# Attention output product as three fp32r passes of high and low parts

**Profiler page.** One profiled execution on the slowest core, in us unless ns is written; L12 is line 12 of the kernel. 1 busy time (PEld: TensorE's weight loads), 2 busy tenths in 40 slices (PEclk: granted clock), 3 DMA queues, 4 the chain that ended last, 5 costly groups with the idle time before them and its releaser, 6 DMA issues. The chain is left out here.

```text
span 2070.1 us, 34792 instructions
## 1 busy us (share of the span) xinstructions
PE 1832.6 (89%) x9955; PEld 1165.9 (56%) x9956; DVE 1246.4 (60%) x3015; ACT 844.1 (41%) x1406; POOL 685.1 (33%) x772
## 2 busy tenths in 40 slices
PE   5999989999989999999999966999999959999980
PEld 2654536545436555436555324777777748888760
DVE  7456665565665566664566538555556736665567
ACT  3255563255542454642555603222222224545441
POOL 3011134011152011160111243444545579540076
PEclk8999999999999999999999987999999979999995
DMA  6222403222404212312222033222221377654498
GB/s 245 64 61 62 106 19 97 57 58 62 108 27 108 61 39 51 98 62 72 62 62 62 22 113 142 92 97 96 97 90 64 124 267 251 217 168 151 137 364 306
DMA packets 105978, 229.61 MB, mean 111 GB/s; under 512 B 22576, under 2 KB 22576, under 8 KB 105824
## 3 DMA queue, kind: packets, MB, share of 16 engines
q1 hardware_dynamic: 89824, 175.30, 28.6%
q0 software_dynamic: 14848, 50.34, 7.1%
q10 hardware_dynamic: 1152, 2.10, 0.3%
HBM read 111.22 MB, written 66.12 MB: 86 GB/s over the span
## 5 line engine op out<-in xcount | busy, mean ns | idle before, releaser
L414 ACT ACTIVATE pr<-sc 128x1024 f32<-128x1024 f32 (+3 forms) x384 | 307.9, 811 | 245.2 <-PE sc L765 242.5
L314 POOL TENSOR_SCALAR_AFFINE_SELECT pr<-pr 128x256 f32<-128x256 f32 x256 | 105.2, 411 | 886.5 <-ACT pr L414 886.2
L785 PE MATMUL O<-pr,V 128*32 128x512 f32 (+3 forms) x3072 | 327.0, 500 | 15.3 <-ACT oD L426 15.3
L524 DVE CUSTOM_DVE_ANT_0 ring<-ring,mask 128x512 f32<-128x512 f32 (+3 forms) x512 | 242.1, 510 | 72.1 <-PE ring L740 68.9
L528 DVE TENSOR_REDUCE mx<-ring 128x1 f32<-128x512 f32 x256 | 170.9, 679 | 165.6 <-PE ring L740 163.7
L765 PEld LDWEIGHTS sc<-stk 128*128 128x128 f32 x768 | 115.0, 188 | 239.0 <-ACT pr L414 140.2
L765 PE MATMUL sc<-stk 128*128 128x512 f32 (+3 forms) x768 | 240.4, 394 | 0.9 <-ACT stk L403 0.9
L740 PE MATMUL ring<-stk 96*128 96x512 f32 (+3 forms) x768 | 205.0, 356 | 17.9 <-DMA stk<-st 6.2
L740 PEld LDWEIGHTS ring<-stk 96*128 96x128 f32 x768 | 135.3, 189 | 62.9 <-DVE mx L524 13.9
L553 DVE RECIPROCAL oD<-oD 128x128 f32<-128x128 f32 x128 | 117.5, 934 | 29.9 <-ACT oD L426 29.9
L511 DVE SCALAR_TENSOR_TENSOR st<-ring,bias,st 128x512 fp32r<-128x512 f32 x64 | 48.1, 751 | 136.3 <-ACT st L388 135.8
(11 more groups left out here) (294 smaller groups left out, 3789.0 us busy)
## 6 DMA issues: line engine op xcount, KB each, us to landing
stk<-st SPq DMA_DIRECT2D x384, 128.0 KB, 2.4
x_e<-xs SPq DMA_DIRECT2D x79, 256.0 KB, 2.7
ys<-y_e SPq DMA_DIRECT2D x79, 256.0 KB, 2.0
xt<-in_L_attn_x_dram SPq DMA_DIRECT2D x16, 512.0 KB, 6.0
st<-in_L_attn_x_dram SPq DMA_DIRECT2D x32, 256.0 KB, 2.7
x1d<-pr SPq DMA_DIRECT2D x32, 256.0 KB, 2.1
raw_e<-in_L_ffn_w_up_dram POOLq DMA_DIRECT2D x16, 512.0 KB, 4.8
raw_e<-in_L_ffn_w_down_dram POOLq DMA_DIRECT2D x16, 512.0 KB, 5.7
```

The lines of the kernel that those rows point to most:

```text
L314: nc.gpsimd.affine_select(out=t, in_=t, compare_op=ALU.is_ge, fill=0.0, base=0, pattern=[[0, 2], [1, P]], channel_multiplier=-1).then_inc( ...
L414: nc.scalar.activation(pr[:, g % PRB, :, off:], sc[g % 2][:, :, off:], ACT.Exp, scale=SCALE).then_inc(exp_done, 1)
L524: last = nc.vector.tensor_tensor_reduce(out=o, in0=o, in1=K.mask[:, CH - w:CH], scale=1.0, scalar=MASKED, op0=ALU.add, op1=ALU.max, accum_ ...
L785: last = nc.tensor.matmul(O[row:row + 32, off:], V[:, col:col + DH], pr[:, g % PRB, e, off:], start=(i == 0), stop=(i == 4 * c + 3))
```

**Starting point.**

- time before, median of 3: 2068.85 us (2067.13 to 2070.73)
- profiled execution: its own time, its span: 2071.89 us, 2070.1 us
- mean granted TensorE clock: 0.962
- TensorE busy: 1832.6 us, 89% of the span
- DVE, ScalarE, GpSimd busy: 1246.4, 844.1, 685.1 us
- fp32 output matmuls (L794): 256 records for 128 matmuls, 119.4 us busy

**Task.**

```python
h = _layernorm(x) * (1 + ca) + sa
kqv = (h @ Wqkv + bqkv).reshape(b, s, 3, 16, 32)
q, k, v = kqv[:, :, 0], kqv[:, :, 1], kqv[:, :, 2]
scores = jnp.einsum('bsnh,btnh->bnst', k, q) / math.sqrt(32)   # then masked
attn = jax.nn.softmax(scores, axis=2)
out = jnp.einsum('bnkq,bknh->bqnh', attn, v).reshape(b, s, 512)
x = x + ga * (out @ Wo + bo)                                   # Wo is 512 x 512
...
x = x + gb * ffn(_layernorm(x) * (1 + cb) + sb)
```

**Modification.** Wo is kept as a high part in SBUF; its low part is computed once, stored to DRAM, and loaded again in every batch into the half of the staging tile `st` that is free by then. The normalised attention output is split too: its high part goes into `hhi` and its low part into `oTr`, which takes the place of a buffer of the prologue. GpSimd splits the first six of the eight pieces between the causal cuts of the last three pairs; DVE splits the last two after all its reciprocals. Each output tile becomes twelve fp32r matmuls in place of four fp32 ones. For the batches after the first, the high part of the next batch's h is taken by ScalarE and no longer by DVE. In the prologue Wo is loaded after the first matmuls, split by ScalarE and DVE, and the count that lets ScalarE write `st` for the first time is given after the prologue's stores.

```diff
--- before.py
+++ after.py
@@ -61,6 +61,8 @@
     M_DUE = [min(NM, -(-NM * (s + 1) // M_STEPS)) for s in range(NST)]
     MT_AT = M_STEPS + 1
     P_AT = (0, 2, 4, 6)
+    SPLIT_AT = ((5, 2), (5, 5), (6, 0), (6, 5), (7, 5), (7, 6))
+    SPLIT_EARLY = len(SPLIT_AT)
 
     NQ = 4
     M_FROM, M_TO = 4 * NQ, 7 * NQ
@@ -130,12 +132,16 @@
         hlo = sb("hlo", [P, NT, KC, P], f32r)
         with nc.sbuf_tensor("wmod_a", [P, KC, 2 * D], f32) as wmod_a:
             pass
+        with nc.sbuf_tensor("st_f", [P, 4, S], f32) as st_f:
+            pass
         st = sb("st", [P, 4, S], f32r)
 
-        late = st[:, 0:2, :].bitcast(f32).rearrange("p a s -> p (a s)")
+        late = st_f[:, 0:2, :].rearrange("p a s -> p (a s)")
         ga_bc, gabo_bc = late[:, 0:D], late[:, D:2 * D]
         xr = late[:, 2 * D:4 * D].rearrange("p (j d) -> p j d", d=D)
         V, S_t = K.V, K.S
+        by_row = lambda two: two.rearrange("p a s -> p (a s)").rearrange("p (k d) -> p k d", k=KC)
+        wo_raw, wolo_f, wolo = by_row(st_f[:, 0:2, :]), by_row(st[:, 2:4, :].bitcast(f32)), by_row(st[:, 2:4, :])
 
         mx = sb("mx", [P, 2, NT, 2])
         negm = sb("negm", [P, NT, 2])
@@ -146,6 +152,8 @@
 
         oD = sb("oD", [P, 2, CH])
         with nc.sbuf_tensor("wmod_b", [P, KC, 2 * D], f32) as wmod_b:
+            pass
+        with nc.sbuf_tensor("oT_low", [P, KC, S], f32r) as oTr:
             pass
         oT = sb("oT", [P, KC, S])
         cT, sig, silu, bv4 = (sb(name, [P, KC, NB]) for name in ("cT", "sig", "silu", "bv4"))
@@ -172,6 +180,7 @@
             return held[-1]
 
         small_in, bias_in, wo_in, bo_in = held_sem("small_in"), held_sem("bias_in"), held_sem("wo_in"), held_sem("bo_in")
+        wohi_ready, wolo_ready, wolo_out = held_sem("wohi_ready"), held_sem("wolo_ready"), held_sem("wolo_out")
         wmod_a_in, rest_in, wraw_in = held_sem("wmod_a_in"), held_sem("rest_in"), [held_sem(f"wraw_in{k}") for k in range(KC)]
         zeroed, consts, sig_done, silu_done, bv_done = held_sem("zeroed0"), held_sem("consts0"), held_sem("sig_done"), held_sem("silu_done"), held_sem("bv_done")
         early_mm, early_ready, turned_done, mod0_ready = held_sem("early_mm"), held_sem("early_ready"), held_sem("turned_done"), held_sem("mod0_ready")
@@ -193,6 +202,7 @@
         mt_done, mt_ready = sem("mt_done"), sem("mt_ready")
         sc_done, exp_done, pv_done, tri_done = sem("sc_done"), sem("exp_done"), sem("pv_done"), sem("tri_done")
         o_copied, o_rec, o_norm = sem("o_copied"), sem("o_rec"), sem("o_norm")
+        o_high, o_split, o_high_last, o_split_last, wolo_in = (sem(n) for n in ("o_high", "o_split", "o_high_last", "o_split_last", "wolo_in"))
         w_done, u_ready, xg_ready, x1_ready = sem("w_done"), sem("u_ready"), sem("xg_ready"), sem("x1_ready")
         freed = {"hT": h_ready, "v": v_ready, "p": p_lo, "m": m_red, "mt": mt_ready, "w": u_ready}
         positions = {}
@@ -216,7 +226,7 @@
             @priming.sync
             def _(sp):
 
-                for s in (u_ready, x1_ready, w_done, pv_done, mt_done, o_copied, *x1_out, *stk_in):
+                for s in (u_ready, w_done, pv_done, mt_done, o_copied, *x1_out, *stk_in):
                     sp.sem_inc(s, PRIMED)
 
         block = ctx.enter_context(nc.Block())
@@ -254,6 +264,7 @@
                         load_rows(b + 1)
                 for s in range(NSLOT):
                     sp.wait_ge(stk_in[s], stk_count(b, s, NPAIR))
+                sp.dma_start(wolo_f, K.wolod.rearrange("k p n -> p k n")).then_inc(wolo_in, 16)
                 sp.dma_start(ga_bc[:, :], K.modd[bass.ds(b, 1), GA, :].broadcast_to([P, D])).then_inc(mod2_in, 16)
                 sp.dma_start(gabo_bc[:, :], K.modd[bass.ds(b, 1), GABO, :].broadcast_to([P, D])).then_inc(mod2_in, 16)
                 for j in range(NT):
@@ -276,18 +287,24 @@
             load_rows(0)
             for k in range(KC):
                 sp.dma_start(K.wraw[:, k, :], K.Wqkv[k * P:(k + 1) * P, :]).then_inc(wraw_in[k], 16)
-            sp.dma_start(K.wo[:, :, :], K.Wo.rearrange("(k p) n -> p k n", p=P)).then_inc(wo_in, 16)
+            sp.wait_ge(early_mm, 1)
+            sp.dma_start(wo_raw, K.Wo.rearrange("(k p) n -> p k n", p=P)).then_inc(wo_in, 16)
             for at, n in zip(pieces, PIECES):
                 sp.dma_start(at, by_piece(n)).then_inc(rest_in, 16)
             sp.dma_start(bo4, K.bo.rearrange("(a n) -> a n", a=1).broadcast_to([NB, D])).then_inc(bo_in, 16)
             sp.wait_ge(early_ready, 2)
             sp.dma_start(K.modd[:, SA, :], early[0:NB, 0, :]).then_inc(early_out, 16)
             sp.dma_start(K.modd[:, CA1, :], early[32:32 + NB, 0, :]).then_inc(early_out, 16)
+            sp.wait_ge(wolo_ready, 1)
+            sp.dma_start(K.wolod.rearrange("k p n -> p k n"), wolo_f).then_inc(wolo_out, 16)
             sp.wait_ge(rest_step, 7)
             for row, at, kind in ((0, 0, GA), (32, 0, GB), (64, 0, SB), (96, 0, CB1), (0, 4, GABO)):
                 sp.dma_start(K.modd[:, kind, :], rest[row:row + NB, at, :]).then_inc(rest_out, 16)
             sp.wait_ge(early_out, 32)
             sp.wait_ge(rest_out, 80)
+            sp.wait_ge(wolo_out, 16)
+            sp.wait_ge(bo_mm, 1)
+            sp.sem_inc(x1_ready, PRIMED)
             with sp.Fori(0, NB - 1) as b:
                 batch(b, True)
             batch(NB - 1, False)
@@ -319,6 +336,18 @@
                 pool.wait_ge(o_rec, b * 8 + n + 1)
                 t = oT[:, hg, c * CH:(c + 1) * CH]
                 nc.gpsimd.tensor_tensor(t, t, oD[:, c, :], ALU.mult).then_inc(o_norm, 1)
+
+            def high_low(b, n):
+
+                hg, c = n // 2, CHUNKS[n % 2]
+                if n == 0:
+                    pool.wait_ge(p_done, b * 16 + 16)
+                pool.wait_ge(o_norm, b * 8 + n + 1 + PRIMED)
+                t, high = oT[:, hg, c * CH:(c + 1) * CH], hhi[:, hg, (1 - c) * CH:(2 - c) * CH]
+                apart(pool)
+                nc.gpsimd.tensor_copy(high, t).then_inc(o_high, 1)
+                pool.wait_ge(o_high, b * SPLIT_EARLY + n + 1)
+                nc.gpsimd.tensor_tensor(oTr[:, hg, c * CH:(c + 1) * CH], t, high.bitcast(f32), ALU.subtract).then_inc(o_split, 1)
 
             def batch(b, more):
                 for p in range(NPAIR):
@@ -329,6 +358,8 @@
                         upper_off(b, p, s)
                         if p % 2 == 0 and p >= 2 and s in (DIAG[1], DIAG[3]):
                             normalise(b, p - 2 + DIAG.index(s) // 2)
+                        if (p, n) in SPLIT_AT:
+                            high_low(b, SPLIT_AT.index((p, n)))
                         if more and p == NPAIR - 1 and n < NT // 2:
                             ln_rstd(b + 1, NT // 2 + n)
                 normalise(b, NPAIR - 2)
@@ -438,6 +469,9 @@
                     last = nc.scalar.activation(h[:, j % 2, k, :], bank[:, k * P:(k + 1) * P], ACT.Identity,
                                                 scale=mod_t[:, 1, k:k + 1], bias=mod_t[:, 0, k:k + 1])
                 last.then_inc(h_ready, 1)
+                if not (isinstance(f, int) and f == 0):
+                    act.wait_ge(h_ready, f * NT + j + 1)
+                    nc.scalar.activation(hhi[:, :, j * P:(j + 1) * P], h[:, j % 2, :, :], ACT.Copy).then_inc(hhi_ready, 1)
 
             def batch(b, more):
                 for j in range(AHEAD_V):
@@ -471,6 +505,8 @@
                 act.wait_ge(wraw_in[k], 16)
                 nc.scalar.activation(K.whi[:, k, :], K.wraw[:, k, :], ACT.Copy).then_inc(w_hi_act, 1)
             act.wait_ge(bias_in, 16)
+            act.wait_ge(wo_in, 16)
+            nc.scalar.activation(K.wohi[:, :, :], wo_raw, ACT.Copy).then_inc(wohi_ready, 1)
             act.wait_ge(rest_mm, 1)
             for i in range(2):
                 nc.scalar.activation(rest[32 * i:32 * i + NB, 1, :], sc[1][32 * i:32 * i + NB, 0, :], ACT.Abs, scale=2.0).then_inc(mag_done, 1)
@@ -497,8 +533,6 @@
                                         ALU.subtract, ALU.mult).then_inc(xn_ready, 1)
 
             def split(f, j):
-                dve.wait_ge(h_ready, f * NT + j + 1)
-                nc.vector.tensor_copy(hhi[:, :, j * P:(j + 1) * P], h[:, j % 2, :, :]).then_inc(hhi_ready, 1)
                 dve.wait_ge(hhi_ready, f * NT + j + 1)
                 nc.vector.tensor_tensor(hlo[:, j, :, :], h[:, j % 2, :, :], hhi[:, :, j * P:(j + 1) * P].bitcast(f32),
                                         ALU.subtract).then_inc(hlo_ready, 1)
@@ -583,6 +617,13 @@
                     layer_norm(b + 1)
                 for n in (NPAIR - 2, NPAIR - 1):
                     o_recip(b, n, range(RPC))
+                for z, n in enumerate((NPAIR - 2, NPAIR - 1)):
+                    hg, c = n // 2, CHUNKS[n % 2]
+                    dve.wait_ge(o_norm, b * 8 + n + 1 + PRIMED)
+                    t, high = oT[:, hg, c * CH:(c + 1) * CH], hhi[:, hg, (1 - c) * CH:(2 - c) * CH]
+                    nc.vector.tensor_copy(high, t).then_inc(o_high_last, 1)
```

(20 more changed lines are left out.)

**Estimate beforehand.** TensorE was taken to bound the output stage. Losses of 5.7 us (three batches), 2.9 (last batch, net), 4 (clock) and 3 (prologue) sum to 15.6, shaded to 14: 2083 us, range 2073 to 2093; slower 0.82.

**Effect.** Change in run time: +0.42%.

The changed kernel takes 2077.21 us (median of 13 runs, 2071.72 to 2082.86) against 2068.5 us for the kernel before (13 runs beside them). The ratio is 1.0042, 95% interval 1.0032 to 1.0053: slower by 8.7 us. (One point of the description of the change needs a word more: `oTr`, called `oT_low` in the profile, lies at the same addresses as `oT`, so the low part of the output overwrites the output in place.)

The account below looks back on a forecast made before the run.

Parts of the forecast that it names:

- The gain of the passes: Output product: twelve fp32r passes take about 2.98 us a tile against 3.60 for fp32, 0.62 us less, 5.0 us a batch.
- The start: First output tile of each batch waits for DVE's split of the seventh piece behind the eighth's reciprocals: 6.9 us later.
- GpSimd's splits: GpSimd's six early splits of the attention output fall mostly into its idle time: 0 to 2 us.
- The lowered clock: A gap of seven us before the output stage may lower TensorE's granted clock: 1 us a batch, 4 in all.
- The prologue: Subtraction for Wo's low part, and ScalarE's first write of the staging tile waiting for the stores: 3 us lost.
- The other side: Late start costs only 3 us a batch, 2 us a batch are won, prologue hides its part: 2061 us; faster 0.07.

**Why the prediction was right, and where its terms were off.**

The forecast was slower, 2083 us in a range of 2073 to 2093; the changed kernel took 2077.2 us, 8.7 more than before, where 14 had been forecast. (Differences in this part are taken from the kernels' ratios to the kernel before, which took 2068.5 us beside the changed kernel and 2070.6 beside the others.) The main cause is the one it named: in each of the four batches the first output tile waits for DVE to split a piece of the output, the seventh of eight, that GpSimd has finished 3.8 us before, because DVE's program has the reciprocals of the eighth first. TensorE stood idle in front of the output product for 26.8 us in four batches, 6.2 before. With that split moved ahead of the reciprocals and nothing else changed, the kernel took 2064.4 us, 15.7 us less than the changed one and 7.0 less than the kernel before.

- **The gain of the passes** was forecast at 0.62 us a tile, from 3.60 us for four fp32 matmuls and 0.24 us from one fp32r pass to the next. With the fp32 product put back and all splits kept, the kernel took 2098.1 us, so the passes return 20.3 us, 0.63 us for each of 32 tiles. The size comes out, but a part of it is another thing: the lowered clock behind the gap costs the first tile of a batch 3.2 us with fp32 and 2.5 us with fp32r, and without that the gain is nearer 0.55 us a tile (an estimate).
- **The start** was forecast 6.9 us late in each batch; it was 6.0 to 6.3 late, 24.5 us in all. DVE's copy and subtraction took 2.03 us (312.06 to 314.09), not 2.3. The forecast counted the whole delay as DVE's. But in three of the four batches TensorE first waited 1.2 us for GpSimd's last causal cut, which GpSimd's two splits at the end of the last pair had pushed back. In the first batch this wait made DVE's reciprocals no later than before (308.76, before 309.08): the kernel before ran its last weighted sums there at a granted clock of 0.62 (304 to 308) and the changed one at 1.00. DVE's part is the 4.7 us by which moving the split shortened the way from the last weighted sum to the first output tile (7.1 to 2.4 us).
- **GpSimd's splits** were said to fall mostly into idle time, 0 to 2 us for the whole run. For four of the six no new wait of TensorE shows in the trace; the last two are the exception, with 3.5 us of waiting for the causal cut. Moved earlier, they gave back 3.1 us, known to some 3 us.
- **The lowered clock** was an estimate of 1 us a batch, 4 in all, on top of what the kernel before loses. With TensorE kept busy through the gap by matmuls that nobody reads, the kernel took 2070.1 us, so the clock costs 8.7 us in the changed kernel, 2.2 a batch. The kernel before pays a part of this too: in its second, third and fourth batch a gap of 1.9 to 2.0 us stood in front of the stage, its clock was 0.57 from 604 to 608, and the first tile of the third batch took 5.37 us instead of 3.60. That is some 1.8 us in each of three batches, and the extra loss is some 3.4 us (an estimate: 8.7 less 5.3), near the forecast. Only its first stage ran at full clock from its start, and there the changed kernel wins least, 2.4 us against 3.8 to 4.9. Rows of the kernel before, two stretches of TensorE and a line of its timeline:

```profile
304.00:308.00 4.00, 3.77 (x34) 0.62 0.00 0
...
604.00:608.00 4.00, 4.00 (x7) 0.57 0.00 0
```
```profile
900.50 5.37 PE L794 MATMUL ring<-wo_sb,oT 128*128 128x512 f32 x8 [1.92 <-POOL oT L321]
```

- **The prologue** was forecast to cost 3 us, and that is the step that failed outright. ScalarE's first write of the staging tile did come 2.4 us later (56.16, 53.76 before), but it then took two in a row where it had waited 2.1 us for each tile of TensorE, and TensorE's next values began at 61.84, before at 61.95. Nothing was lost. ScalarE's first write in the kernel before and after:

```profile
53.76 0.69 ACT L388 ACTIVATE st<-ring,bias 128x512 fp32r<-128x512 f32 x1 [2.21 <-PE ring L731]
```
```profile
56.16 1.27 ACT L419 ACTIVATE st<-ring,bias 128x512 fp32r<-128x512 f32 x2 [4.73 <-SPq L307]
```

- **The other side** was said to be a start only 3 us late and 2061 us. With DVE's split of the seventh piece moved ahead of the reciprocals of the eighth, the starts came 1.3 to 2.6 us later than in the kernel before, 7.1 us in four batches, and the time was 2064.4 us. So that way was real, and one order of two loops away.

The sum of 15.6 us was too high by the prologue's 3 us, by 3.1 us in the starts (27.6 forecast, 24.5 measured), and by little else: in the four stages together the traces show 15.2 us won, where the forecast had 15 after the clock (three times 5 and once 4 us, less 4). How much of the 15.2 comes from ScalarE taking the high part of the next batch's h in place of DVE is not shown; no run changed that alone.

The rows on the clock go with the Trainium skill, page "TensorE: Matmul & The Clock Gate", section "Part 1: The HAM clock gate": it gives 1.2 and 2.4 GHz as the two levels and 426.7 ns from one matmul of 512 columns to the next at the lower one. This trace agrees there, 0.43 us at a granted clock of 0.50. For the higher one the page gives 215.7 ns; here an fp32r pass took 0.23 us, and the measurement decides.

DVE's own times depended on GpSimd. The same copy took 0.36 us where it began 0.17 us ahead of GpSimd's multiplication and 1.49 us behind GpSimd's addition to the staging tile, and the same subtraction took 1.63 us beside GpSimd's multiplication and 0.69 us alone. So 0.9 us of the first tile's wait stem from GpSimd in this way, and they went as well when the split was moved: copy and subtraction then took 1.15 us (309.48 to 310.63). In the changed kernel's first batch:

```profile
313.50 1.71 POOL L370 TENSOR_TENSOR st_f<-st_f 128x512 f32<-128x512 f32 x1
314.01 1.49 DVE L624 CAST hhi<-oT 128x512 fp32r<-128x512 f32 x1
...
315.54 0.69 DVE L626 TENSOR_TENSOR oT_low<-oT,hhi 128x512 fp32r<-128x512 f32 x1
```

The Trainium skill, page "SBUF — State Buffer", section "SBUF: two separate sides", says that the two engines share a pair of ports as an exclusive lock: when DVE runs in a two-port mode, or reads two inputs from SBUF while GpSimd reads SBUF, the later one waits for the whole instruction of the other. The copy that ends at 315.50, 0.29 us after GpSimd's addition at 315.21, agrees with that, as does the subtraction that ended at 314.09, 0.55 us after GpSimd's multiplication (312.23 to 313.54).

**What to carry to other kernels.**

When a product is split into cheaper passes, its operands get extra steps, and the last operand's steps stand between the stage and its start: work out first when the first tile can start, by each engine's program order, and put the split of the piece that is needed first ahead of work on pieces that are needed later. Here that order alone decides between 8.7 us lost and 7.0 won. A gap in TensorE's work can cost more than its length, so its price includes the slower passes behind it; ask the same of the kernel before, which may pay that price already, as it did here in three of four batches.

**What the runs showed of the hardware.**

- Matmuls that nobody reads made the kernel faster. With 26 of them in each gap (6.2 us), the granted clock stayed at 1.00, where it had been 0.50 for the first tile of the output stage, and the whole run became 8.7 us shorter although the stage started no earlier.
- Gaps of the same length ended at different clocks. With DVE's split of the seventh piece moved, the first batch had a gap of 2.00 us, and the clock was 0.50 from 312 to 316; the second batch had a gap of 1.99 us, and the clock stayed at 1.00. TensorE was partly idle ahead of both, busy for 2.65 of 4 us from 304 to 308 and for 2.18 of 4 us from 600 to 604. What decides is not shown. Stretches of that run, first batch and second:

```profile
304.00:308.00 4.00, 2.65 (x26) 1.00 0.00 0
...
312.00:316.00 4.00, 4.00 (x11) 0.50 0.00 0
```
```profile
600.00:604.00 4.00, 2.18 (x30) 1.00 0.01 2
604.00:608.00 4.00, 2.67 (x12) 1.00 0.00 0
```
